# A graph network on one core: the last turned one-hots of each block are copied out of PSUM by VectorE instead of ScalarE

## The chip, the core and the metric

One core of a Trainium2 chip. The metric is the time of one execution on the device in microseconds, the median of several runs. The engines are TensorE (PE; PEld is its weight load), VectorE (DVE), ScalarE (ACT), GpSimd (POOL) and SyncE (SP, which here only issues DMAs).

## The reference

Four graph layers on 3125 nodes with 64 features, each followed by adding the input and a layer norm. `src` and `dst` hold 53125 edges, 3125 of them self-loops, sorted by `dst`.

```python
# layer 0: ten hops with degree norms
h0 = h = features
for _ in range(10):
    msg = (h * norm_src[:, None])[src]
    h = 0.9 * (segment_sum(msg, dst, n) * norm_dst[:, None]) + 0.1 * h0
# layer 1: h = (1 + eps) * x + segment_sum(w[:, None] * x[col], row, n), w zero on self-loops
# layer 2: three attention layers over edges (node and edge products, sigmoid attention, sums by dst, layer norm)
# layer 3: three hops with norm = deg_inv[row] * w * deg_inv[col], products with theta_forward, theta_backward
```

## The kernel before, in words

The 3125 nodes lie in B = 25 blocks of 128 (P). A first part ranks the edges on the chip and GpSimd scatters their records into a table, so that the edges of one block of destinations lie in J = 26 tiles of 128 slots: one tile for each block of sources, and an extra one. `send_and_build` then turns these records into the matrices that the later layers work with. That is the build stage, and the change is in it.

The build stage runs over 25 blocks `b`. Each has Q = 7 units: `ORDER` puts the end unit (q = 6, only two tiles) first, then q = 0 to 5 with four tiles each. `u` counts units over all blocks, so `u % 7` is 0 for the end unit, 1 for q 0, and so on to 6 for q 5, the last unit of a block. For one unit:

- VectorE makes the one-hots of both ends of the edges (L2164), 1024 columns in bf16, or 512 for the end unit, and multiplies one of them with the edge weights (L2170).
- ScalarE widens the other one to f32 (L2219).
- TensorE turns the one-hots into PSUM (L2274), sums counts (L2280), degrees (L2286, L2288) and weights (L2295).
- The turned one-hots are copied from PSUM to `hot_out` by VectorE (L2155) or ScalarE (L2187); `by_act(u)` says by which.
- ScalarE copies the counts (L2196) and the weights (L2200) out and issues the stores of `hot_out` and `w_out` (L2205, L2208).

When a block begins, VectorE first splits its records in three bf16 parts (`prepare`, L2132 to L2148), TensorE turns those parts (L2264), and ScalarE copies them out (L2224) and stores them once a block (L2211).

The order on every engine is its program order, tied by semaphores. The program of VectorE lags with the copy: it makes the one-hots of unit `u`, copies the turned ones of unit `u - 1` if they are its own, then weighs unit `u`. ScalarE widens unit `u`, copies the attributes at the first unit of a block, and then handles unit `u - 1`: turned one-hots if they are its own, counts, weights; then it issues the stores of unit `u - 2`.

The turned data go to two halves of `turn_ps`, used in turn: `turn_of(u)` numbers them, with one more for the attributes of each block. TensorE may write a half only when its last content has been copied:

```python
r = turn_of(u) % 2
if turn_of(u) >= 2:
    pe.wait_ge(hot_taken[r], turn_of(u) // 2)
```

The attributes use half 0; the last unit of a block and the end unit of the next block both use half 1. `hot_out` has three buffers, so both kinds of copy wait for the store of three units earlier. The weight sums have two buffers, and VectorE waits for the weights of two whole units earlier before it makes new one-hots.

## Time and profile before

| | |
|---|---|
| median of 3 runs | 3083.32 us (3081.52 to 3083.56) |
| profiled execution | 3084.98 us |
| its span, first to last instruction | 3079.8 us |
| PE busy | 2456.7 us, 80% |
| DVE busy | 2053.9 us, 67% |
| ACT busy | 865.7 us, 28% |
| POOL busy | 608.1 us, 20% |
| mean granted TensorE clock | 0.891 |
| build stage, from the first records' split to the next stage | 348.0 to 803.4 us |

The shares are averages over stages that work differently, so they say little on one stage. Times in the rows below count from the first instruction of the profiled execution. A wait is read from idle time of an engine and the instruction that released it. The granted clock is a fraction of 2.4 GHz, so 0.50 is the lower of its two levels, 1.2 GHz.

### The profile page before, as it was taken

To read this page: it belongs to the slowest core of one execution; us is meant where nothing else is said; L and a number is where in the kernel's file an instruction comes from. 1 tells how busy PE (TensorE), PEld (TensorE's weight loads), DVE (VectorE), ACT (ScalarE), POOL (GpSimd) and SP (SyncE) were. 2 spreads that over 40 slices of the span, in tenths; PEclk is the share of its full clock that TensorE was granted. 3 is DMA by queue.
4 is the path that set the end of the run, shared out by engine and by line. 5 is a ranking of instruction groups with operands and counts; after the bars stand their busy time and mean duration, and the time that the engine had idled before them with its cause. 6 is when DMAs were issued, how large, how long until landed. Compare 5 with 4: busy or idle time off the path is not lost. (4 is left out here: it accounts for less than half of the span.)

```text
span 3079.8 us, 85192 instructions
## 1 busy us (share of the span) xinstructions
PE 2456.7 (80%) x31941; PEld 2216.6 (72%) x31942; DVE 2053.9 (67%) x5155; ACT 865.7 (28%) x2453; POOL 608.1 (20%) x1022
## 2 busy tenths in 40 slices
PE   2011478888799999967799999899998999948996
PEld 2011477877799999952699998899998999923445
DVE  6899888888644444331688888788887898830002
ACT  0000378888300000000333333343333333300001
POOL 0077777771000000000011112111111000000000
PEclk7555688898899999988799999999998999969996
DMA  1255366665200000058233332333332333248871
GB/s 49 80 162 159 114 203 206 205 217 209 94 2 2 2 2 2 2 198 371 77 127 126 126 126 101 114 116 125 124 126 103 126 130 139 108 170 363 341 318 36
DMA packets 119318, 415.61 MB, mean 135 GB/s; under 512 B 32508, under 2 KB 57912, under 8 KB 96312
## 3 DMA queue, kind: packets, MB, share of 16 engines
q1 hardware_dynamic: 49954, 319.48, 27.6%
q10 hardware_dynamic: 55846, 91.91, 8.3%
q0 software_dynamic: 13312, 1.30, 0.5%
q8 instruction: 151, 2.47, 0.3%
q14 instruction: 55, 0.45, 0.1%
HBM read 318.82 MB, written 93.79 MB: 134 GB/s over the span
## 5 line engine op out<-in xcount | busy, mean ns | idle before, releaser
L2903 PE MATMUL e_z_ps<-e_weighted_hot,e_edge 128*128 128x128 f32 x3900 | 555.0, 284 | 29.5 <-PE e_edge_ps L2889 15.1
L3106 DVE TENSOR_SCALAR e_weighted_hot<-iota_free,att_dst_loc,e_attention 128x128 f32<-128x128 f32 x1950 | 563.9, 351 | 1.8 <-ACT e_attention L2981 0.9
L2883 PE MATMUL e_edge_ps<-e_node_parts,e_hot_in 128*128 128x128 bf16 (+1 forms) x5850 | 540.6, 220 | 11.4 <-POOLq L3072 10.3
L2903 PEld LDWEIGHTS e_z_ps<-e_weighted_hot,e_edge 128*128 128x128 f32 x3900 | 480.5, 193 | 41.0 <-issue 23.9
L2886 PE MATMUL e_edge_ps<-e_node_parts,e_hot_in 128*128 (+1 forms) x5850 | 490.7, 193 | 0.0
L2055 POOL DMA_INDIRECT bucket_slots<-sent_rec,sent_index x416 | 426.6, 1025 | 272.6 <-DVE sent_index L2108 146.2
L2883 PEld LDWEIGHTS e_edge_ps<-e_node_parts,e_hot_in 128*128 128x128 bf16 x5850 | 395.2, 99 | 21.7 <-POOLq L3072 11.7
L2978 ACT COPY e_edge<-e_edge_ps 128x256 f32<-128x256 f32 (+1 forms) x525 | 187.3, 357 | 719.2 <-DVE e_scored L3093 667.3
L2886 PEld LDWEIGHTS e_edge_ps<-e_node_parts,e_hot_in 128*128 128x128 bf16 x5850 | 357.7, 98 | 0.1
L2354 PE MATMUL chip_hop_ps<-fast_parts_even,counts_on_chip 128*128 128x192 bf16 x3125 | 263.8, 248 | 23.6 <-DVE fast_parts_even L2372 12.3
L2354 PEld LDWEIGHTS chip_hop_ps<-fast_parts_even,counts_on_chip 128*128 128x128 bf16 x3125 | 261.4, 99 | 25.9 <-issue 23.7
L3093 DVE SCALAR_TENSOR_TENSOR e_scored<-e_edge_ps,att_wa 128x256 f32<-128x256 f32 (+1 forms) x525 | 211.1, 402 | 79.8 <-PE e_edge_ps L2889 71.2
L2354 PE MATMUL chip_hop_ps<-fast_parts_odd,counts_on_chip 128*128 128x192 bf16 x3125 | 258.6, 246 | 0.0
L2354 PEld LDWEIGHTS chip_hop_ps<-fast_parts_odd,counts_on_chip 128*128 128x128 bf16 x3125 | 257.9, 98 | 0.0
L2423 DVE TENSOR_REDUCE fast_hop_total<-chip_hop_ps 128x320 f32<-128x960 f32 x50 | 57.9, 1158 | 293.1 <-PE chip_hop_ps L2354 293.1
L3098 DVE TENSOR_REDUCE e_logit<-e_scored 128x4 f32<-128x256 f32 (+1 forms) x525 | 210.5, 401 | 46.8
L2164 DVE TENSOR_TENSOR build_hots<-build_held_ps,build_recs 128x1024 bf16<-128x1024 f32 x150 | 182.8, 1219 | 26.9 <-PE build_weight_ps L2295 26.5
L2525 PE MATMUL by_norm_acc<-by_norm_rows,last_scaled_even 128*64 128x512 f32 (+1 forms) x700 | 152.5, 578 | 58.1 <-DMA by_norm_rows<-weight_rows 57.3
L2979 ACT ACTIVATE e_edge<-e_edge_ps 128x256 f32<-128x256 f32 (+1 forms) x525 | 196.9, 375 | 0.0
L2889 PE MATMUL e_edge_ps<-att_w_attr,e_attr_in 128*128 128x128 bf16 x1950 | 196.0, 220 | 0.0
L2295 PE MATMUL build_weight_ps<-build_src_w,build_dst_f 128*128 128x128 f32 x1200 | 190.1, 307 | 2.0 <-ACT build_dst_f L2219 1.2
L3046 POOL TENSOR_TENSOR e_newton<-e_inv 128x2 f32<-128x2 f32 (+1 forms) x117 | 22.8, 195 | 777.9 <-DVE e_inv L3139 764.0
(300 smaller groups left out, 3297.0 us busy)
## 6 DMA issues: line engine op xcount, KB each, us to landing
e_hot_in<-hot_rows SPq DMA_DIRECT2D x75, 1664.0 KB, 6.6
by_norm_rows<-weight_rows SPq DMA_DIRECT2D x57, 1600.0 KB, 21.4
by_weight_rows<-weight_rows SPq DMA_DIRECT2D x25, 1600.0 KB, 23.2
hot_rows<-build_hot_out ACTq DMA_DIRECT2D x150, 256.0 KB
weight_rows<-build_w_out ACTq DMA_DIRECT2D x150, 256.0 KB
send_keys<-key_rows SPq DMA_DIRECT2D x16, 1664.0 KB
e_attr_in<-attr_cols SPq DMA_DIRECT2D x75, 224.0 KB, 7.0
bucket_slots<-sent_rec,sent_index POOLq DMA_INDIRECT x416
```

What stands on the lines that cost most here:

```text
L2055: nc.gpsimd.indirect_dma_start(out=g.bucket_slots[:, :], out_offset=bass.IndirectOffsetOnAxis(ap=g.index[:, c:c + 1], axis=0), in_=g.rec[: ...
L2295: mm = nc.tensor.matmul(weight_ps[:, u % 2, to * P:(to + 1) * P], dst_at(b, of)[:, t, :], src_at(b, of)[:, t, :], start=(k == 0), stop=(k ...
L2354: mm = nc.tensor.matmul(ps[:, place(m + (p + q) % 2 * 8)], counts[:, q * G + m, k * P:(k + 1) * P], parts[p][:, k, :, :].rearrange("p t d ...
L2883: nc.tensor.matmul(place[:, D:3 * D], hot_at(r, 0, j), of(j if j < B else b, k, slice(D, 3 * D)), start=(t % 2 == 0 and k == 0), stop=Fals ...
L2886: nc.tensor.matmul(place[:, D:2 * D], hot_at(r, 1, j), of(b, k, slice(0, D)), start=False, stop=False, skip_group_check=True)
L2889: mm = nc.tensor.matmul(edge_ps[:, s, t, 0:2 * D], attr_in[:, r, q * P:(q + 1) * P], w.attr[:, t, l, :], start=False, stop=(t % 2 == 1), s ...
L2903: mm = nc.tensor.matmul(z_ps[:, r, 0:P], edge[:, q, t, :], weighted[:, q, t, :], start=(q == 0 and t == 0), stop=(4 * q + t == J - 1))
L2978: nc.scalar.copy(edge[:, q, 0:k, 0:D], edge_ps[:, s, 0:k, 2 * D:3 * D])
L2979: nc.scalar.activation(edge[:, q, 0:k, D:2 * D], edge_ps[:, s, 0:k, 0:D], ACT.Relu).then_inc(edge_done, 1)
L3093: nc.vector.scalar_tensor_tensor(out=scored[:, s, 0:k, :], in0=edge_ps[:, s, 0:k, D:2 * D], scalar=0.0, in1=w.wa2[:, l, :].unsqueeze(1).br ...
L3098: nc.vector.tensor_reduce(logit[:, q, 0:k], scored[:, s, 0:k, :], AX.X, ALU.add).then_inc(scored_done, 1)
L3106: ins = nc.vector.tensor_scalar(weighted[:, q, t, :], g.iota_free[:, :], w.dst_loc[:, bass.ds(tile, 1)], att[:, q, t:t + 1], ALU.is_equal, ...
```

## The change

The function that gives a unit's copy to ScalarE loses its second condition. Before, ScalarE copied units with `u % Q` of 1, 3, 5 and 6, and VectorE those of 0, 2 and 4. After it, ScalarE has 1, 3 and 5, and VectorE 0, 2, 4 and 6. Both engines already hold a `take_hots` for their units, called where `by_act` says so. No tile, buffer, semaphore or store is altered.

```diff
-    by_act = lambda u: u % Q % 2 == 1 or u % Q == Q - 1
+    by_act = lambda u: u % Q % 2 == 1
```

The lines of VectorE's loop in which the copy of the last unit of a block then stands, between the one-hots and the weighing of the next block's end unit:

```python
if u and not by_act(u - 1):
    take_hots(u - 1, *units[u - 1])
dve.wait_ge(hot, u + 1)
```

Of the kernel before, what the change touches and what calls it, by code (L numbers as in the profile page):

```python
# [1941 lines left out]
def send_and_build(nc, g, S, edge_memory, counts_memory):  # L1942

    B, T, CH, J, Q = S.blocks, S.in_tiles, S.rank_half, S.per_block, S.quads
# [6 lines left out]
    unit_of = {bq: u for u, bq in enumerate(units)}  # L1951
    whole = lambda b, q: b * (Q - 1) + q
    before = lambda b, q, k: unit_of[divmod(whole(b, q) - k, Q - 1)] if whole(b, q) >= k else None
    by_act = lambda u: u % Q % 2 == 1 or u % Q == Q - 1
    turn_of = lambda u: u // Q * (Q + 1) + 1 + u % Q
    with ExitStack() as ctx:
        sem = lambda name: ctx.enter_context(semaphore(nc, name))
# [1429 lines left out]
def by_bucket(nc, g, S, build_memory, edge_memory):  # L3387

    B = S.blocks
    with ExitStack() as ctx:  # L3390
        right = lambda name, shape, dt=F32: ctx.enter_context(nc.sbuf_tensor(name, shape, dt, side="right"))
        with ExitStack() as ctx1:
            send_and_build(nc, g, S, edge_memory, ctx1)
            build_memory.close()
            g.hs = right("hop_hs", [P, B, D])
            g.w_inv = right("fast_w_inv", [P, B])
            hop_layer(nc, g, S)
        with ExitStack() as ctx1:
            g.lw = LayerWeights(S, lambda name, shape, dt=F32: ctx1.enter_context(nc.sbuf_tensor("att_" + name, shape, dt)))
            weighted_layer(nc, g, S)  # L3400
            attention_by_bucket(nc, g, S)
        last_layer_by_rows(nc, g, S)
        store_features(nc, g, S)
# [60 lines left out]
```

## Rows read from the trace of the kernel before

**Rows 1.** Windows, build stage: length, busy time (and count) by engine, clock, DMA share, GB/s.
```profile
348.00:803.40 455.40, 371.95 (x4725) 355.86 (x4725) 384.92 (x679) 365.99 (x652) 271.91 (x280) 0.87 0.60 204
```

**Rows 2.** Waits from 365.8 to 803.4 us: total us, times, longest.
```profile
PE build_turn_ps L2274 <- ACT build_hot_out L2187: 54.2, 24, 2.3
DVE build_hot_out L2155 <- PE build_turn_ps L2274: 29.2, 24, 1.3
DVE build_hots L2164 <- PE build_weight_ps L2295: 24.4, 27, 1.9
...
DVE degrees L2176 <- PE build_weight_ps L2295: 1.4, 1, 1.4
```

**Rows 3.** Timeline of VectorE at one boundary: start, duration, idle before and its releaser.
```profile
650.69 1.22 DVE L2164 TENSOR_TENSOR build_hots<-build_held_ps,build_recs 128x1024 bf16<-128x1024 f32 x1
651.83 0.68 DVE L2155 COPY build_hot_out<-build_turn_ps 128x1024 bf16<-128x1024 bf16 x1
652.42 0.68 DVE L2170 TENSOR_TENSOR build_src_w<-build_hots,build_held_ps 128x512 f32<-128x512 bf16 x1
...
656.96 0.68 DVE L2164 TENSOR_TENSOR build_hots_end<-build_held_ps,build_recs 128x512 bf16<-128x512 f32 x1
657.68 0.42 DVE L2170 TENSOR_TENSOR build_src_w_end<-build_hots_end,build_held_ps 128x256 f32<-128x256 bf16 x1
658.02 1.22 DVE L2164 TENSOR_TENSOR build_hots<-build_held_ps,build_recs 128x1024 bf16<-128x1024 f32 x1
660.37 0.42 DVE L2155 COPY build_hot_out<-build_turn_ps 128x512 bf16<-128x512 bf16 x1 [1.13 <-PE build_turn_ps L2274]
660.71 0.68 DVE L2170 TENSOR_TENSOR build_src_w<-build_hots,build_held_ps 128x512 f32<-128x512 bf16 x1
661.30 1.22 DVE L2164 TENSOR_TENSOR build_hots<-build_held_ps,build_recs 128x1024 bf16<-128x1024 f32 x1
662.55 0.69 DVE L2170 TENSOR_TENSOR build_src_w<-build_hots,build_held_ps 128x512 f32<-128x512 bf16 x1
664.17 1.22 DVE L2164 TENSOR_TENSOR build_hots<-build_held_ps,build_recs 128x1024 bf16<-128x1024 f32 x1 [0.93 <-PE build_weight_ps L2295]
```

**Rows 4.** Timeline of TensorE at the same boundary.
```profile
654.39 0.61 PE L2274 MATMUL build_turn_ps<-build_ident_b,build_hots 128*128 128x128 bf16 x8
...
655.27 1.14 PE L2295 MATMUL build_weight_ps<-build_src_w,build_dst_f 128*128 128x128 f32 x8
657.11 0.56 PE L2264 MATMUL build_turn_ps<-build_ident_b,build_parts 128*128 128x128 bf16 x7 [0.70 <-DVE build_w_cols L2148]
659.94 0.38 PE L2274 MATMUL build_turn_ps<-build_ident_b,build_hots_end 128*128 128x128 bf16 x4 [2.27 <-ACT build_hot_out L2187]
...
660.63 0.97 PE L2274 MATMUL build_turn_ps<-build_ident_b,build_hots 128*128 128x128 bf16 x8
...
662.08 2.06 PE L2295 MATMUL build_weight_ps<-build_src_w,build_dst_f 128*128 128x128 f32 x8
```

**Rows 5.** Timeline of ScalarE and its DMA queue (ACTq), the same stretch.
```profile
652.40 0.34 ACTq L2205 DMA_DIRECT2D hot_rows<-build_hot_out  x1
...
657.99 0.90 ACT L2224 COPY build_attr_out<-build_turn_ps 128x896 bf16<-128x896 bf16 x1
...
658.78 1.01 ACT L2187 COPY build_hot_out<-build_turn_ps 128x1024 bf16<-128x1024 bf16 x1
```

**Rows 6.** Windows shortly after TensorE's restart, first and last of 24 boundaries.
```profile
371.80:374.00 2.20, 2.20 (x24) 2.14 (x25) 2.17 (x4) 0.85 (x3) 1.65 (x2) 0.50 0.42 137
...
784.30:786.50 2.20, 2.20 (x25) 2.14 (x24) 2.17 (x3) 0.83 (x3) 0.00 (x0) 0.50 0.22 83
```

**Rows 7.** Copies of the turned tile: ns min/median/max, first and last start.
```profile
L2187 ACT COPY build_hot_out<-build_turn_ps x100: 1004/1006/1036, 355.1 to 798.0; 128x1024 bf16<-128x1024 bf16 x100
L2155 DVE COPY build_hot_out<-build_turn_ps x75: 415/680/682, 352.4 to 793.2; 128x1024 bf16<-128x1024 bf16 x50, 128x512 bf16<-128x512 bf16 x25
```

**Rows 8.** Windows at two of 11 pauses in L2525 matmuls: one pause, after it, after the last.
```profile
2787.90:2789.90 2.00, 0.06 (x2) 0.00 (x0) 0.00 (x0) 0.00 (x0) 0.00 (x0) 1.00 1.00 429
2789.90:2794.40 4.50, 4.46 (x16) 1.81 (x18) 0.00 (x0) 0.00 (x0) 0.00 (x0) 0.62 1.02 433
...
2835.60:2840.10 4.50, 4.47 (x24) 1.99 (x26) 0.00 (x0) 0.00 (x0) 0.00 (x0) 1.00 0.29 125
```

## The prediction

> **What bounds the kernel now.** I read the slices of the page first, to find the stretch that the changed line works in, then its windows, its waits, and last the timelines of VectorE, TensorE and ScalarE around one block boundary. The build stage lies between 348.0 and 803.4 us, 455.4 us of the 3079.8 us span. Its window [rows 1] shows no engine full: VectorE is busy 384.92 us (85%), TensorE 371.95, ScalarE 365.99, DMA at 0.60 of its time. So what is waited for decides, not the shares. The list of waits from the second block on [rows 2] has two kinds on VectorE: 29.2 us ahead of its copy of the two-tile end unit (24 times), and 24.4 us ahead of building one-hots (27 times). Both end on TensorE. TensorE in turn waited 54.2 us, 24 times, at most 2.3 us each, for one ScalarE copy, L2187. Twenty-four is the number of boundaries between 25 blocks.
>
> One boundary shows the chain. VectorE makes the next block's end one-hots at 656.96 (done 657.64) and the one-hots of q 0 at 658.02 (done 659.24), then stands 1.13 us until 660.37 for the turned end unit, and 0.93 us until 664.17 for the weight sums of q 0 [rows 3]. TensorE finishes the old block at 656.41, turns the attributes from 657.11 to 657.67, and then does nothing for 2.27 us, until 659.94, because the PSUM buffer that the end unit needs is still full [rows 4]. ScalarE empties it last in a queue: its cast waits for the end one-hots, then comes the attribute copy, and only at 658.78 the copy, for 1.01 us [rows 5]. The buffer had been ready since before 655.27, when TensorE went on to weights [rows 4]. After the restart the granted clock is at its lower level, 1.2 GHz, in each of the 24 boundaries (0.50 to 0.57; first and last shown) [rows 6], and the weight matmuls of q 0 take 2.06 us against 1.14 before [rows 4]. That slow stretch causes the second VectorE wait.
>
> **What the change does.** The last unit of each block (u % 7 = 6, q 5, four tiles, 1024 columns) is copied by VectorE instead of ScalarE: 25 copies. In the program order of VectorE that copy stands behind the next block's record splits and end one-hots, and ahead of the weighed end one-hots.
>
> **Cost on VectorE.** The same shape takes 0.680 us on VectorE (50 times) and 1.006 us on ScalarE (100 times) [rows 7]. What counts is the pitch. One-hots, copy, weighing start at 650.69, 651.83, 652.42, so 1.73 us from one-hots to weighing; without a copy it is 1.25 us (661.30 to 662.55) [rows 3]. The difference, 0.48 us, is less than the copy because it covers the wait for the one-hots' own completion. 24 x 0.48 = 11.5 us added. The 25th copy lies in the 1.40 us that VectorE stands before reducing the degrees [rows 2], and costs nothing; without that cover, 0.6 us. Here a rule of the Trainium skill speaks against the change. The rows above are dearer for ScalarE. Perfetto Trace Analysis, § Optimizing Scalar/DVE Operations, puts the data access to PSUM at about 125 ns on VectorE and 51 ns on ScalarE, and advises handing work to ScalarE when VectorE is saturated. By its figures the moved copies would cost 25 x 0.07 = 1.9 us in access, an estimate from that page; by the row they are 0.33 us shorter each. The advice is a rival below.
>
> **Time freed at the first wait.** The end one-hots start at 656.96; by the pitches the copy starts 0.60 later, at 657.56, ends at 658.24, and TensorE may turn the end unit there instead of at 659.94, 1.70 us earlier. The one-hots of q 0 start 0.48 later, 658.50, and end at 659.72. The copy of the end unit would start 1.14 after their start, at 659.64; TensorE needs 0.43 us from restart to that copy (659.94 to 660.37), so it is ready at 658.67. The wait goes, by a margin of 0.97 us. VectorE gains its 1.13 and also 0.08 (without the wait the copy overlaps the end of the one-hots: 1.14 after the start, not 1.22).
>
> **Time freed at the second wait.** VectorE then weighs q 0 at 659.98, makes the one-hots of q 1 at 660.58, weighs at 661.83 and is ready for q 2 at 662.43. TensorE starts on q 0 at 659.76. At the upper clock level one unit takes 2.02 us from its turning to the end of its weights (654.39 to 656.41), so it ends near 661.8, before 662.43, and the wait goes. At the lower level it takes 3.51 us (660.63 to 664.14) and ends at 663.27: a wait of 0.87 us stays [rows 3, 4].
>
> **Will the clock still fall?** The trace of before has no such boundary. TensorE would stand from 656.41 to 657.11 (0.70), 657.67 to 658.24 (0.57) and about 659.1 to 659.76 (0.7), together 2.0 us, where it now stands 2.97. The bounds are: never, or at all 24. The nearest rows are 11 pauses of 1.85 to 2.36 us in the matmuls of L2525, in which TensorE was nearly idle; after 2 of them the mean clock of the next 4.5 us was 0.62, after 9 it was 1.00 [rows 8]. I take 2 in 11, some 5 of the 24 boundaries: 5 x 0.87 = 4.4 us. The Trainium skill, TensorE: Matmul & The Clock Gate, § HAM oscillation, describes a kernel in which the pauses between groups of matmuls re-throttle the clock every time; by it all 24 would fall, which is the second case below.
>
> **ScalarE and the queues.** ScalarE loses a 1.01 us copy ahead of its count and weight copies at each boundary; it was hidden behind VectorE and stays so, worth nothing by itself. The DMA of that buffer is still issued by ScalarE, after the same weight copy, and the wait for the semaphore is met sooner. On SP the record loads keep their order. At the very end the ScalarE copy at 798.0 [rows 7] stands before the last stores, whose landing ends the stage: next copy 0.91 us after it, so 0.9 us gained. One cover must hold: VectorE's copy now itself waits until the store from three units earlier has landed, with everything of VectorE behind it. That store (q 2) was issued at 652.40 [rows 5] and is needed at 657.56. It must land in 5.2 us. ScalarE's copy at 658.78 needed it too and did not wait for it, so it lands within 6.4 us, and the wait lies between 0 and 1.22 us; I take 0, since VectorE's copy at 651.83 also had its store three units back.
>
> **Sum.** First waits 29.2, second waits 24.4, overlap 51 x 0.08 = 4.1, end 0.9: 58.6 us less. Copies 11.5, clock 4.4: 15.9 us more. Net 42.7 us less. The profiled execution took 3084.98 us (span 3079.8); that gives 3042.3, and on the median of 3083.32 it gives 3040.6, so 3041. Nothing behind the stage changes; it starts earlier.
>
> **The cases.**
> 1. *The waits go, the clock falls at few boundaries* (0.68). With no fall 47.1 us less, 3036; with 10 falls 38.4 less, 3045. The margins of the single boundary, 0.97 and 0.6 us, speak for it.
> 2. *The waits for the turned unit go, the clock falls at every boundary* (0.17). 24 x 0.87 = 20.9 instead of 4.4: 26.2 less, 3057. For it: 24 of 24 now [rows 6]. Against: the largest pause falls from 2.27 to 0.7 us.
> 3. *Part of the gain goes to a new wait* (0.07), such as VectorE waiting 1.22 us for a store at each boundary: 29.3 of the 42.7 lost, 3070.
> 4. *No change* (0.04): TensorE's restart is held by something that the wait for L2187 hides. VectorE's extra 0.48 then disappears in its own 1.13. 3083. Against: the end unit needs only that buffer and its one-hots, done at 657.64.
> 5. *Slower* (0.04): VectorE, the busiest engine, is the pace, and its waits of 2.40 us per boundary come back elsewhere, in front of later one-hots. Then 11.5 is added and 0.9 saved: 3094. It decides from the point where less than 0.48 of the 2.40 us is freed. This is the case that the page's advice on a saturated VectorE would give. For it: 85% busy [rows 1]. Against: both waits of VectorE are traced to TensorE's restart.
>
> The range reaches from 3034 to 3060 and holds cases 1 and 2, about 8 in 10 with what may be off in the pitches; within case 1 alone it is 3034 to 3047. The runs of before differ by 2 us, so a change of 0.2% (6 us) is about what can be told: faster 0.92, within 0.2% 0.04, slower 0.04.
>
> **What would show it.** Right: L2187 with 75 copies and L2155 with 100 (75 of 1024 columns at 0.68 us); no wait of TensorE for ScalarE's L2187 at boundaries, and one of about 0.6 us for VectorE's L2155; VectorE's 29.2 us gone; the wait for weights under 5 us; stage mean clock up from 0.87 [rows 1] to about 0.96; the stage from 455 to about 413 us. Wrong: idle time ahead of L2155 that ends on a DMA; waits for L2295 still near 20 us (case 2); 24 falls of the clock; VectorE idle in front of later units (case 5).

## The result, and the profile after

The changed kernel takes 3050.39 us (median of 4 runs, 3042.42 to 3052.69), the kernel before 3082.42 us beside it. The ratio is 0.9892, with a 95% interval of 0.9873 to 0.9911: 32 us faster. A second set of runs of the same two kernels gave 3049.54 against 3082.02, ratio 0.9896 [0.9881, 0.9911]. The predicted 3041 is 9 us too low; the measurement lies inside 3034 to 3060, but outside the 3034 to 3047 of the likeliest case alone.

The profiled execution took 3049.77 us, with a span of 3044.8 us, 35 us less than before. The build stage in the windows view shows its length, then busy time and count by engine, clock, DMA share and GB/s. The first line is the whole stage, answering to [rows 1]. The next two are shortly after TensorE's restart at two boundaries, answering to [rows 6]: one where the clock fell, and one where it did not.

```profile
347.10:767.00 419.90, 360.04 (x4725) 337.08 (x4725) 392.60 (x704) 341.25 (x627) 271.81 (x280) 0.93 0.65 221
...
602.50:605.80 3.30, 3.30 (x29) 3.24 (x30) 2.62 (x4) 2.22 (x6) 2.39 (x4) 0.50 0.78 268
454.90:458.20 3.30, 3.30 (x52) 3.15 (x53) 3.27 (x5) 2.21 (x6) 2.67 (x3) 1.00 0.84 286
```

The stage is 419.9 us long instead of 455.4, so all of the gain lies in it. Its mean clock rose from 0.87 to 0.93. At half the clock TensorE got 29 matmuls done in the time in which it otherwise did 52. Read in steps of 0.2 us, the clock falls to 0.50 after 15 of the 24 boundaries, each time for some 3.4 us; in the kernel before it fell at all 24 (6 times for twice as long). The falls are not scattered: boundaries 1 to 5, 8 to 11, 14 to 16 and 19 to 21 have one, the others none.

The waits of TensorE and VectorE from 365.8 us to the stage's end (total us, times, longest), which answer to [rows 2]:

```profile
PE build_turn_ps L2264 <- DVE build_w_cols L2148: 17.3, 24, 1.1
PE build_turn_ps L2274 <- DVE build_hot_out L2155: 16.8, 24, 0.7
PE build_turn_ps L2274 <- DVE build_hots L2164: 12.3, 24, 0.5
...
DVE build_hots L2164 <- PE build_weight_ps L2295: 12.2, 15, 1.2
DVE degrees L2176 <- PE build_weight_ps L2295: 0.7, 1, 0.7
```

TensorE no longer waits for ScalarE's L2187; at each boundary it has three shorter pauses, 46.4 / 24 = 1.9 us together. VectorE's 29.2 us in front of the end unit's copy are gone. Its waits for weight sums are 12.2 us, 15 times: as many as the clock fell. The copies are shown by the view by tile (ns min/median/max, first and last start), beside [rows 7]:

```profile
L2155 DVE COPY build_hot_out<-build_turn_ps x100: 405/679/691, 351.5 to 760.2; 128x1024 bf16<-128x1024 bf16 x75, 128x512 bf16<-128x512 bf16 x25
L2187 ACT COPY build_hot_out<-build_turn_ps x75: 1000/1005/1007, 354.2 to 760.1; 128x1024 bf16<-128x1024 bf16 x75
```

Here is VectorE's timeline at one boundary with a fall, beside [rows 3]:

```profile
599.64 0.68 DVE L2164 TENSOR_TENSOR build_hots_end<-build_held_ps,build_recs 128x512 bf16<-128x512 f32 x1
600.24 0.68 DVE L2155 COPY build_hot_out<-build_turn_ps 128x1024 bf16<-128x1024 bf16 x1
600.84 0.41 DVE L2170 TENSOR_TENSOR build_src_w_end<-build_hots_end,build_held_ps 128x256 f32<-128x256 bf16 x1
601.16 1.21 DVE L2164 TENSOR_TENSOR build_hots<-build_held_ps,build_recs 128x1024 bf16<-128x1024 f32 x1
602.30 0.41 DVE L2155 COPY build_hot_out<-build_turn_ps 128x512 bf16<-128x512 bf16 x1
...
604.47 0.69 DVE L2170 TENSOR_TENSOR build_src_w<-build_hots,build_held_ps 128x512 f32<-128x512 bf16 x1
606.03 1.23 DVE L2164 TENSOR_TENSOR build_hots<-build_held_ps,build_recs 128x1024 bf16<-128x1024 f32 x1 [0.88 <-PE build_weight_ps L2295]
```

And here is TensorE's, beside [rows 4]:

```profile
599.78 0.57 PE L2264 MATMUL build_turn_ps<-build_ident_b,build_parts 128*128 128x128 bf16 x7 [0.78 <-DVE build_w_cols L2148]
601.06 0.38 PE L2274 MATMUL build_turn_ps<-build_ident_b,build_hots_end 128*128 128x128 bf16 x4 [0.72 <-DVE build_hot_out L2155]
...
602.43 1.02 PE L2274 MATMUL build_turn_ps<-build_ident_b,build_hots 128*128 128x128 bf16 x8 [0.52 <-DVE build_hots L2164]
603.26 0.63 PE L2280 MATMUL build_count_ps<-build_hots 128*128 128x128 bf16 x4
603.94 2.06 PE L2295 MATMUL build_weight_ps<-build_src_w,build_dst_f 128*128 128x128 f32 x8
```

The copy sits where it was said to; the end unit's copy starts 1.14 us after the one-hots of q 0 (601.16 to 602.30), with no wait; and the slow weights (2.06 us) cost VectorE 0.88 us before q 2. A block is timed here from the start of its record splits (L2132) to that of the next block's. Of the 23 blocks that have a boundary ahead of them and a next split, the 8 without a fall last 15.8 to 15.9 us. The pitches of before add up to as much: 656.96 - 654.88 for the splits, 1.54 for the end unit, then 2.08, 1.85, 2.33, 1.85, 2.33 and 1.85 for q 0 to q 5, together 15.9. The 15 with a fall last 16.5 to 17.4, on average 0.97 us longer than the 8.

### The profile page after: what moved, and what is told of

Same layout as the page of the kernel before. It is cut to its first block and busy times, and to the rows that moved or that the text cites. A ratio compares the mean times of both kernels' runs of the same rounds, so it can differ in the third digit from the quotient of the medians.

```text
span 3044.8 us, 85192 instructions
## 1 busy us (share of the span) xinstructions
PE 2447.2 (80%) x31941; PEld 2198.2 (72%) x31942; DVE 2060.7 (68%) x5180; ACT 841.1 (28%) x2428; POOL 608.0 (20%) x1022
## 5 line engine op out<-in xcount | busy, mean ns | idle before, releaser
L2903 PE MATMUL e_z_ps<-e_weighted_hot,e_edge 128*128 128x128 f32 x3900 | 553.1, 284 | 29.5 <-PE e_edge_ps L2889 15.1
L2525 PE MATMUL by_norm_acc<-by_norm_rows,last_scaled_even 128*64 128x512 f32 (+1 forms) x700 | 150.5, 572 | 59.8 <-DMA by_norm_rows<-weight_rows 59.0
```

The lines of the kernel that those rows point to most:

```text
L2903: mm = nc.tensor.matmul(z_ps[:, r, 0:P], edge[:, q, t, :], weighted[:, q, t, :], start=(q == 0 and t == 0), stop=(4 * q + t == J - 1))
```

## The experiments

The theory: VectorE loses time at a boundary in two ways. It waits for the turned end unit because the half of PSUM is emptied late, and it waits for weight sums because TensorE's clock falls after its pauses. The change ends the first and, in part, the second. There are two rivals. Either the low clock only goes along with the late restart and costs nothing itself, or the gain came from relieving ScalarE.

**Spare matmuls in the pauses.** TensorE multiplies the identity with itself into columns of the degree bank that nothing reads. There are three places for them: before the wait for the parts, behind the turned parts, and behind the weights of the end unit. `before_filled` is the kernel before with 10, 36 and 0 of them, `after_filled` the changed kernel with 10, 8 and 10. This is the edit of `before_filled`:

```diff
+            def fill(count):
+                for _ in range(count):
+                    nc.tensor.matmul(deg_ps[:, 2 * P:3 * P], g.ident_b[:, :], g.ident_b[:, :],
+                                     start=False, stop=False, skip_group_check=True)
...
                 if u % Q == 0:
+                    if b:
+                        fill(10)
                     pe.wait_ge(prepared, b + 1)
...
                     mm.then_inc(turned, 1)
+                    if b:
+                        fill(36)
...
                 mm.then_inc(summed, 1)
+                if b and u % Q == 0:
+                    fill(0)
```

> The kernel before, with 10 spare matmuls (identity by identity, into unused columns of the degree bank) before TensorE waits for the next block's parts and 36 behind the turned parts, from the second block on; nothing else changes. Theory (the second wait of VectorE comes from the lower clock, the first from the late copy on ScalarE): no fall of the clock at a boundary, the 24 us of waits for weights go, the 29 us of waits for the turned end unit stay; about 26 us below the kernel before, 3056. Rival (all of the gain comes from the earlier restart, and the clock only goes with it): the waits for weights stay, 3082.

Measured 3050.07 us against 3081.91, ratio 0.9903 [0.9888, 0.9918]. In its profile the clock never falls from the first boundary to 766 us, shortly before the last block ends, as the windows line shows (granted clock 1.00). Below it are VectorE's waits to the end of the stage.

```profile
366.00:766.00 400.00, 380.45 (x5630) 361.57 (x5630) 364.32 (x649) 345.24 (x623) 258.94 (x266) 1.00 0.66 223
...
DVE build_hot_out L2155 <- PE build_turn_ps L2283: 24.9, 22, 1.1
DVE build_hot_out L2155 <- issue: 2.3, 2, 1.1
DVE degrees L2176 <- PE build_weight_ps L2304: 1.5, 1, 1.5
DVE build_hot_out L2155 <- DMA hot_rows<-build_hot_out: 0.5, 2, 0.3
DVE build_hots L2164 <- PE build_weight_ps L2304: 0.4, 2, 0.2
```

The first wait stays at 1.13 us for each boundary, and the second, 24.4 us before, is 0.4 us. So the low clock made the second wait, and it alone is worth 31.8 us in this kernel. What the late copy is worth comes out of `after_filled` and `scalar_early_filled` below. The forecast of 3056 was 6 us too high; each interval here is some 4.6 us wide to either side.

> The changed kernel, with 10 spare matmuls before the wait for the parts, 8 behind them and 10 behind the weights of the end unit, from the second block on. Theory: no fall instead of 15, the 12.2 us of waits for weights go and 0.08 us of overlap for each; some 13 us below the changed kernel, 46 below the one before, 3036 to 3038, and runs closer together than the 10 us of the changed kernel. Rival (the waits for weights have another cause, such as ScalarE's widening): 3050.

Measured 3035.0 us (3029.77 to 3036.93), ratio 0.9848 [0.9835, 0.9862]. No fall; one wait of 0.3 us for weights is left. That is 15 us below the changed kernel, against 13 expected. It is also 15.1 us below `before_filled`: so much is the moved copy worth when the clock holds in both kernels, with its cost on VectorE already paid. Its runs spread over 7 us. The two sets of the changed kernel spread over 10 and 4 us, so the spread says nothing about the falls.

**The changed kernel again, and one pause filled.** The second kernel has 8 spare matmuls behind the turned parts and none elsewhere.

```diff
                     mm.then_inc(turned, 1)
+                    if b:
+                        fill(8)
```

> The changed kernel once more, unaltered, beside the next two on one chip. Theory (the number of boundaries at which the clock falls differs from run to run, at 0.84 us each): 3050 with a spread of several us, more than the 7 us of the kernel before, and 10 to 18 falls in the profiled execution. Rival (the spread of the first runs was of the chip they ran on): within 3 us of each other.

Measured 3049.54 us (3047.09 to 3051.14). The profile shows 12 falls, and 12 waits for weights of together 8.6 us. The number of falls does differ between executions (15 and 12). They come in groups again: boundary 4, then 7 to 9, 12 to 14, 17 to 19, 22 and 23. The spread, 4 us, was smaller than expected and does not tell the two apart. Three falls at 0.97 us are less than the spread of a kernel anyway.

> The changed kernel with only the 8 spare matmuls behind the turned parts, so that one of TensorE's three pauses at a boundary (0.6 to 0.7 of some 2.0 us) is filled. Theory (what TensorE does around the restart decides on the fall, and the copy of the turned end unit and the clock are the only two causes): fewer falls than 15 but not none, some 3 to 8; 3040 to 3045. Rival (only the longest pause counts, which stays 0.8 us long): 3050, about 15 falls.

Measured 3035.28 us (3032.28 to 3040.78), ratio 0.9854 [0.9839, 0.987], and no fall at all. The 3 to 8 falls that were expected did not come, and 8 matmuls of some 0.06 us gave as much as 28. The first line below is the windows view from the first boundary on, with the clock at 1.00. The others are TensorE at one boundary.

```profile
366.00:750.00 384.00, 337.33 (x4730) 312.86 (x4728) 375.72 (x668) 324.15 (x602) 256.93 (x264) 1.00 0.68 232
...
607.62 0.56 PE L2271 MATMUL build_turn_ps<-build_ident_b,build_parts 128*128 128x128 bf16 x7 [0.87 <-DVE build_w_cols L2148]
608.03 0.61 PE L2258 MATMUL build_deg_ps<-build_ident_b 128*128 128x128 bf16 x8
608.81 0.38 PE L2283 MATMUL build_turn_ps<-build_ident_b,build_hots_end 128*128 128x128 bf16 x4 [0.17 <-DVE build_hot_out L2155]
...
610.18 0.62 PE L2283 MATMUL build_turn_ps<-build_ident_b,build_hots 128*128 128x128 bf16 x8 [0.52 <-DVE build_hots L2164]
```

The longest pause, 0.87 us, is no shorter than without them (0.78 in the timeline above), and the clock holds. So the rival of this run, that only the longest pause counts, is ruled out. The run filled one pause, the middle one. Whether it acts by the sum of the pauses or by being this one was not tried.

**ScalarE keeps the copy, but makes it earlier.** Two places in ScalarE's order were tried. In `scalar_early` it copies the last unit before it even waits for the end unit's one-hots:

```diff
-                if by_act(u):
+                if by_act(u) and u % Q != Q - 1:
                     take_hots(u, b, q)
...
             for u, (b, q) in enumerate(units):
+                if u and u % Q == 0:
+                    take_hots(u - 1, *units[u - 1])
                 act.wait_ge(hot, u + 1)
...
             last = len(units) - 1
+            take_hots(last, *units[last])
```

> The kernel before, but ScalarE makes the copy of a block's last unit ahead of widening the next end unit instead of behind it and behind the attributes. Theory (what counts is when the half of PSUM is emptied, not the engine): the first waits go as in the changed kernel, without the 11.5 us on VectorE; TensorE's pauses are 0.7 and 0.7 us, so the clock falls at some boundaries; 58 us less than before plus 0.84 us for each fall: 3025 with none, 3033 with 10, 3045 with 24. Rival (the gain came from taking work off ScalarE, which then falls behind with the end unit): no better than the changed kernel, 3050 or more.

Measured 3031.84 us (3028.09 to 3034.64), ratio 0.9843 [0.9829, 0.9856]: 50 us below the kernel before and 18 below the changed one. With 2 falls the expectation comes to some 3027; the profiled execution, in which the 2 falls were seen, took 3028.09, and the median is 4 us above that. ScalarE had room for the early copy. Its timeline at a boundary:

```profile
476.37 0.60 ACT L2200 COPY build_w_out<-build_weight_ps 128x512 f32<-128x512 f32 x1
476.84 1.04 ACT L2187 COPY build_hot_out<-build_turn_ps 128x1024 bf16<-128x1024 bf16 x1
477.85 0.40 ACT L2221 CAST build_dst_f_end<-build_hots_end 128x256 f32<-128x256 bf16 x1
```

The copy fits into the time in which ScalarE waited for the end one-hots anyway, and the cast still starts with them, at 477.85. TensorE turns the end unit at 478.02, 0.2 us after its one-hots. The clock falls at 2 boundaries. VectorE's pitch there, without the copy:

```profile
477.13 0.68 DVE L2164 TENSOR_TENSOR build_hots_end<-build_held_ps,build_recs 128x512 bf16<-128x512 f32 x1
477.85 0.42 DVE L2170 TENSOR_TENSOR build_src_w_end<-build_hots_end,build_held_ps 128x256 f32<-128x256 bf16 x1
478.19 1.22 DVE L2164 TENSOR_TENSOR build_hots<-build_held_ps,build_recs 128x1024 bf16<-128x1024 f32 x1
```

From the end one-hots to those of q 0 it is 1.06 us, against 1.52 in the changed kernel (599.64 to 601.16). The shortest blocks last 15.3 to 15.5 us, against 15.8 to 15.9. That is the 0.48 us of the prediction. So the gain comes from the earlier time at which the half of PSUM is free, and VectorE is not needed for it; it costs its 0.48 us. The relief of ScalarE was not what gave the gain, since here it keeps all its copies. What is left on VectorE shows the next bound:

```profile
DVE build_hot_out L2155 <- DMA hot_rows<-build_hot_out: 2.6, 5, 0.9
DVE build_hots L2164 <- PE build_weight_ps L2298: 1.9, 3, 1.2
```

VectorE now begins to meet the stores of `hot_out` from three units earlier. They are of the kind of case 3 of the prediction, but all stand ahead of VectorE's copies in the middle of a block.

> The kernel of the run before this one, with 10 spare matmuls before the wait for the parts and 10 behind the weights of the end unit. Theory: no fall of the clock, no wait of VectorE between the first and the last block: 3083 - 58 = 3025. Rival (the spare matmuls delay real ones): at or above the same kernel without them.

Measured 3025.92 us (3024.01 to 3031.3), ratio 0.9819 [0.9806, 0.9832]: the lowest median, 56 us below the kernel before. No fall, and VectorE waits 4.4 us in 9 waits for those stores. Whether the spare matmuls help this version is not settled: the two intervals overlap. Against `before_filled`, where the clock holds too, it is 24.1 us: so much is the early copy worth without a cost on VectorE. Against `after_filled` it is 9.1 us; with 3.4 us more of waits for stores (4.4 and 1.0) that makes 12.5 for VectorE's copies, where 11.5 was forecast.

**A half step.** In `scalar_swapped` ScalarE makes the copy behind the widening of the end unit, but ahead of the attribute copy. The first condition is altered so that the very last unit is still copied where it was.

```diff
-                if by_act(u):
+                if by_act(u) and (u % Q != Q - 1 or u == len(units) - 1):
                     take_hots(u, b, q)
...
+                if u and u % Q == 0:
+                    take_hots(u - 1, *units[u - 1])
                 if u % Q == 0:
                     act.wait_ge(turned, b * (Q + 1) + 1)
```

> The kernel before, but ScalarE makes the copy of a block's last unit ahead of the attribute copy, though still behind widening the end unit. TensorE may restart about 0.9 us earlier, half of what the change gave. Theory (VectorE's first wait falls by as much as the restart comes earlier, its second wait by the boundaries without a fall): first wait 0.2 to 0.3 instead of 1.2 us, clock falls at nearly all boundaries, 3055 to 3060. Rival (any restart before 659 does, since VectorE is then the pace): 3045 or less.

Measured 3060.1 us (3058.82 to 3063.61), ratio 0.9935 [0.9921, 0.9949], at the upper end of what the theory had.

```profile
PE build_turn_ps L2276 <- ACT build_hot_out L2187: 34.8, 24, 1.5
...
DVE build_hots L2164 <- PE build_weight_ps L2297: 21.5, 21, 1.9
DVE build_hot_out L2155 <- PE build_turn_ps L2276: 8.4, 24, 0.5
```

VectorE's first wait fell from 29.2 to 8.4 us (0.35 a boundary, where 0.2 to 0.3 was expected), with a restart 0.8 us earlier. The clock still fell at 20 boundaries, and the waits for weights are nearly those of before.

The table sets the pauses of TensorE at one boundary beside the falls in each profiled execution. The pauses are the waits of L2264 and L2274 (these lines have other numbers in edited kernels), summed and divided by 24.

| kernel | pauses, us | falls in 24 |
|---|---|---|
| before | (54.2 + 18.2) / 24 = 3.0 | 24 |
| scalar_swapped | (34.8 + 18.7) / 24 = 2.2 | 20 |
| changed, twice | 46.4 / 24 = 1.9 | 15, 12 |
| after_filled_middle | 36.1 / 24 = 1.5 | 0 |
| scalar_early | 33.5 / 24 = 1.4 | 2 |

In all these kernels the pause before the turned parts stays near 0.7 us. What varies most is the pause before the turned end unit, from 2.3 us down to some 0.2. So the table can't tell the sum from this one pause, and its last two rows are not in order.

## Why the prediction came out as it did

- **The first wait** was right in place and size. 29.2 us were forecast to go, and went. The single boundary runs as worked out: copy 0.60 after the end one-hots, restart behind it, end unit's copy at a pitch of 1.14. Its price is confirmed roughly. From `before_filled` to `after_filled` 15.1 us were gained; with the 11.5 us of added copies that is 26.6, against 29.2 + 1.9 of overlap + 0.9 at the end. From `before_filled` to `scalar_early_filled` it is 24.1, and 28.0 with the 3.9 us by which the waits for stores grew.
- **The cost on VectorE**, 0.48 us for each copy, was right: the pitches at the boundary differ by 1.52 - 1.06 = 0.46 us with and without it. The copy itself takes 0.679 us, as before. The Trainium skill, VectorE: DVE Perf Modes, § The TRN2 errata, has a cycle table. An estimate from it is 120 cycles and half of 1024 at 0.96 GHz, 0.66 us, for VectorE, and 172 + 1024 cycles at 1.2 GHz, 1.00 us, for ScalarE. The trace agrees within 4%, with 0.679 and 1.005.
- **The second wait** was right in cause and in price for each fall: 0.87 us forecast, 12.2 / 15 = 0.81 us of wait and 0.08 of overlap measured; whole blocks are 0.97 us longer with a fall.
- **The number of falls is the term that was mis-sized.** The prediction put "2 in 11, some 5 of the 24 boundaries". There were 15, and 12 in a second execution. Ten more at 0.87 us are 8.7 us. Put into the sum, 42.7 less 8.7 gives 34.0, where the profiled execution shows 3084.98 - 3049.77 = 35.2. That is nearly all of the 9 us by which the forecast was too low. Where no fall is left, the sum holds: the prediction has 3036 for it, and `after_filled` took 3035.0. The row that the 5 falls were taken from has single pauses of 2 us between long full stretches of matmuls. It also counts only 11 of the pauses from 1.85 to 2.36 us in L2525. The trace of before has four more, two without a fall (ending at 2905.1 and 2990.4) and two with one:

```profile
2912.70:2917.20 4.50, 4.40 (x14) 1.70 (x16) 0.00 (x0) 0.00 (x0) 0.00 (x0) 0.62 0.99 424
...
2997.90:3002.40 4.50, 4.43 (x16) 1.81 (x18) 0.00 (x0) 0.00 (x0) 0.00 (x0) 0.62 1.03 438
```

That makes 4 in 15, some 6 of 24, and would have mended little: the rows were too unlike a boundary. The boundary has three pauses of together 1.9 us with only short work between them, and the clock fell after 15 and 12 of 24 of them, about twice as often. The largest pause being only 0.7 us, which was put against case 2, was no argument: in `after_filled_middle` the largest stayed and the clock held, and without the spare matmuls it fell. The Trainium skill, TensorE: Matmul & The Clock Gate, § A second HAM failure mode, describes frequent short idle times between groups of matmuls that make the clock swing. The trace agrees in kind: the clock swings between 1.00 and 0.50 from boundary to boundary.

- **Case 2**, a fall everywhere, did not come, and its 3057 is 7 us too high. The result lies between cases 1 and 2, beyond the 10 falls that case 1 reckoned with; that it is inside the range is owed to case 2 being in it too. The kernel of the Trainium skill, TensorE: Matmul & The Clock Gate, § HAM oscillation, which the prediction set beside case 2, waits some 3 to 5 us for DMA each time. No pause at a boundary here is longer than 1.1 us, so it was a distant match. **Case 4** (no change) and **case 5** (slower, by the advice to relieve a busy VectorE) are ruled out: VectorE is 93.5% busy now (392.60 of 419.90 us), and the only wait left in front of its one-hots is the 12.2 us of the 15 falls.
- **Case 3**, a wait for the stores, is absent from the changed kernel's first profile and is 0.3 us in its second. It grows where blocks get shorter (1.0 us in `after_filled` and `after_filled_middle`, 2.6 and 4.4 in the two versions of `scalar_early`). None of these waits stands ahead of the moved copy, so its cover was rightly judged to hold.
- **ScalarE's relief** was priced at nothing, and `scalar_early`, which does without it and is faster, bears that out. The 0.9 us at the end of the stage were not tried by themselves; the wait ahead of the degrees fell from 1.4 to 0.7 us.
- Of the signs named in advance, the wait for weights ("under 5 us", measured 12.2), the mean clock ("about 0.96", 0.93) and the stage ("about 413", 419.9) missed, all three by the falls.

What stays open is at which of the boundaries the clock falls. The two executions of the changed kernel differ in it, and yet in both the falls come in groups of mostly three to five with two free boundaries between them, which does not look like chance. It is also open whether the sum of the pauses matters or the middle one. The counts of falls are from one profiled execution of each kernel, two of the changed one.

## What to carry to other kernels

When an engine stands in front of a buffer, look for the copy that empties it and for what stands ahead of that copy in its engine's program order. Moving the copy forward in the same queue gave 50 us, moving it to the busiest engine 32 us. After TensorE's pauses look at the granted clock, and do not judge by the longest pause alone: here it stayed as it was when the falls went. Do not take the share of falls from pauses in another stage either. Eight spare matmuls at each boundary, less than half a microsecond of work at the upper clock, were worth 14 us here, where VectorE waited for the matmuls behind the pause.

## What the runs showed of the hardware

A few small matmuls whose result nobody reads kept TensorE's clock at its upper level, 2.4 GHz, in this kernel, though they fill only some 0.43 of 1.9 us of pauses (46.4 - 36.1 us over 24 boundaries). With them the fall is absent at all 24 boundaries of the profiled execution; without them it came at 15 and 12. Spare matmuls in all three pauses (28 of them) gave no more: 3035.0 against 3035.3 us.

A copy of 128x1024 bf16 out of PSUM lengthens VectorE's sequence by less than its own time: 0.46 to 0.48 us of pitch for a copy of 0.68 us.
